# Masked softmax attention on one core: which operand of the last product is loaded and which streams

## The chip, the core and the metric

The kernel runs on one core of one Trainium2 chip. Times are device microseconds of an execution. The engines are TensorE (PE in the profile, its matrix loads PEld), VectorE (DVE), ScalarE (ACT), GpSimd (POOL) and SyncE (SP), which issues all transfers here. Each engine takes its instructions in the order written for it and waits for others by semaphores.

## The reference

```python
def reference(x, adj, L0_gnn_input, L0_gnn_weight):        # x (6144, 128), adj (6144, 6144) int32
    h = jnp.maximum(_layernorm(x, axis=-1), 0.0)
    ...
    anchor_adj = jnp.einsum('md,de,ne->mn', h, weight, input)      # input (6144, 128), weight (128, 128)
    scores = jnp.where(adj > 0, anchor_adj, NEG_PAD)
    atten = jax.nn.softmax(scores / TEMPERATURE, axis=1)
    return x + atten @ input
```

Here V stands for `input`. All is f32; the kernel computes with f16 pairs, a high part and a low part, and leaves out the product of two low parts.

## The kernel before

**Data that stays.** V is kept as two f16 arrays, `v_hi` and `v_lo`, 128 rows of V to a chunk of 128 columns (48 chunks). `ut_hi` and `ut_lo` hold weight times V, turned, against which the scores are taken.

**Pairs and slots.** The 6144 rows of x are worked off as 24 pairs (j) of two blocks of 128 rows (b). A pair has 24 slots (STEPS), so that slot G = 24 j + g runs through the kernel. In each slot TensorE makes 512 columns of scores, slots g = 0 to 11 for block 0, g = 12 to 23 for block 1: three products of 512 columns (lines 417 to 419), into one of two buffers of 1024 columns. Two slots make a unit of 1024 columns.

**From scores to probabilities.** VectorE makes the mask of a unit out of `adj` (line 690) and adds it to the scores with the running maximum (line 707), the latter in odd slots. TensorE may write the scores of a unit (slot 2n) only once the unit before the last (n - 2) has been read: `pe.wait_ge(masked_done, unit - 1)`. At the end of a block VectorE makes the bias of the exponential (lines 716 and 721), in slots 11 and 23. ScalarE takes the exponentials (line 553).

**Turning the probabilities.** For the last product the probabilities must be turned. The rows of both blocks are taken together, in tiles of 256 columns of adj, four to a unit. Tiles 0 and 1 are turned by TensorE (line 433), copied as f16 high part by ScalarE (`pt_hi`, line 534), and VectorE makes the low part (`pt_lo`, line 727): slots g = 0, 1, 4, 5, ... 20, 21 of a later pair. Tiles 2 and 3 are split by ScalarE and GpSimd (lines 545 and 363) and turned by transfers (`planes_t`).

**The product with V.** `multiply_tile` (lines 457 to 459) makes three products of 256 columns for each of a tile's two chunks. The part of V is the loaded matrix and the turned probabilities of both blocks stream, so that the result in `ps_out` has V's columns by partition and x's rows along it: it is turned. After the last tile of a pair ScalarE copies it (`copy_out_t`, line 560), TensorE turns it back (`turn_out`, line 472), and VectorE scales it by the inverse of the row sums, adds x (`finish`, line 742) and SyncE stores it. The inverse is made in `invert_sum` (lines 732 and 734), in slots 12 and 22.

**What sets the order.** There is no scheduler: each engine runs through the slots G, and a few constants say in which slot of which pair a step stands (`TURN`, `PV_PE`, `PV_DMA`, `COPY`, `TURN_OUT`, `FINISH`). The last product of pair j stands in slot 24 j + 58, its copy in 60, its turn in 62, its finish in 63, that is slot 15 of pair j + 2. Within a slot VectorE does mask, low part of a turned tile, masked scores with maximum and bias, finish, inverse sum, in this order.

Of the kernel before, what the change touches and what calls it, by code (L numbers as in the profile page):

```python
# [5 lines left out]
ALU = mybir.AluOpType  # L6
ACT = mybir.ActivationFunctionType
# [6 lines left out]
P = 128  # L14
# [24 lines left out]
def gnn_attention(nc, x, adj, inp, weight, out):  # L39
# [27 lines left out]
    TURN = STEPS + 4  # L67
    PV_PE = TURN + 3
    PV_DMA = STEPS + 11
    COPY = PV_DMA + PER_UNIT * UNITS + 1  # L70
    TURN_OUT = COPY + 2
    FINISH = TURN_OUT + 1
    Q_TURN = 18
    Q_SCALE = 19
    END = STEPS * PAIRS + FINISH + 1
# [45 lines left out]
    with ExitStack() as ctx:  # L121
        def sb(name, shape, dt):
            return ctx.enter_context(nc.sbuf_tensor(name, shape, dt))
# [4 lines left out]
        def sem(name):  # L128
            return ctx.enter_context(nc.semaphore(name))

        v_hi = sb("v_hi", [P, N], F16)
        v_lo = sb("v_lo", [P, N], F16)
        ut_hi = sb("ut_hi", [P, N], F16)
        ut_lo = sb("ut_lo", [P, N], F16)

# [36 lines left out]
        out_t = sb("out_t", [P, 2 * P], F32)  # L172
        out_sb = sb("out_sb", [P, 2, D], F32)

        ps_scores = psum("ps_scores", [P, 2, UNIT], F32)
# [46 lines left out]
        out_t_copied = sem("out_t_copied")  # L222
        out_turned = sem("out_turned")
        out_ready = sem("out_ready")

        block = ctx.enter_context(nc.Block())
# [1 line left out]

        vt = probs[:, VT_SLOT:VT_SLOT + UNITS, :].rearrange("p u n -> p (u n)")
        v_stage = probs[:, V_SLOT:V_SLOT + UNITS, :].rearrange("p u n -> p (u n)")  # L230

        def blocks_of(rows):

# [147 lines left out]
        def _(pe):  # L381
# [55 lines left out]
            def multiply_tile(j, u, a):  # L437
                p = place[j, u, a]
                if p == first_of[j] and j >= 2:
                    pe.wait_ge(out_ready, j - 1)  # L440
                if j == 0 and a == 0:
                    pe.wait_ge(v_lo_done, u + 1)
                if crosses(u, a):
                    d = dma_tile[j, u, a]
                    pe.wait_ge(planes_turned[d % PLANE_RING], 16 * (d // PLANE_RING + 1))
                    s, high, low = d % PLANE_RING, planes_t[:, :, 0], planes_t[:, :, 1]
                else:
                    t = pe_tile[j, u, a]
                    pe.wait_ge(pt_lo_done, t + 1)
                    s = t % PT_RING  # L450
                    high, low = (x.rearrange("p s c b m -> p s c (b m)") for x in (pt_hi, pt_lo))
                for c in range(CH_TILE):
                    ch = (PER_UNIT * u + a) * CH_TILE + c
                    v = slice(ch * P, (ch + 1) * P)
                    hi, lo = high[:, s, c, :], low[:, s, c, :]
                    acc = ps_out[:, j % 2, 0, :]
                    nc.tensor.matmul(acc, v_hi[:, v], hi, start=(p == first_of[j] and c == 0), stop=False)  # L457
                    nc.tensor.matmul(acc, v_lo[:, v], hi, start=False, stop=False)  # L458
                    last = nc.tensor.matmul(acc, v_hi[:, v], lo, start=False,  # L459
                                            stop=(p == last_of[j] and c == CH_TILE - 1))  # L460
                last.then_inc(pv_done, 1)

            def add_magnitudes():
# [1 line left out]
                pe.wait_ge(magnitude_ready, 2)  # L465
                nc.tensor.matmul(ps_scores[:, 0, BANK:BANK + 2], ones[:], magnitude[:], start=True, stop=True
                                 ).then_inc(bound_ready, 1)

            def turn_out(j):
                pe.wait_ge(out_t_copied, j + 1)  # L470
                for b in range(2):
                    last = nc.tensor.transpose(ps_out[:, j % 2, 1, b * P:(b + 1) * P], out_t[:, b * P:(b + 1) * P],  # L472
                                               ident[:])
                last.then_inc(out_turned, 1)

            def transpose_v(h):
                if h % 2 == 0:
# [16 lines left out]
            for G in range(END):  # L494
                j, g = divmod(G, STEPS)
                if j < PAIRS:
                    scores(j, g)
                if j == 0 and g + 2 < HALF:
                    project_v(g + 2)
                for a in range(PER_UNIT):  # L500
                    for jj, u in at(G, TURN + a, PER_UNIT, UNITS):
                        if not crosses(u, a):
                            turn_tile(jj, u, a)
                for a in range(PER_UNIT):
                    for jj, u in at(G, PV_PE + a, PER_UNIT, UNITS):
# [5 lines left out]
                for jj, _ in at(G, TURN_OUT, 1, 1):  # L511
                    turn_out(jj)
                if g == Q_TURN and j + 1 < PAIRS:
                    transpose_h(j + 1)

        @block.scalar
        def _(act):
# [35 lines left out]
                nc.scalar.activation(piece, piece, ACT.Exp, bias=exp_bias[:, b:b + 1], scale=1.0,  # L553
                                     accum_out=unit_sum[:, b, u:u + 1]).then_inc(exp_done[b], 1)

            def copy_out_t(j):
                act.wait_ge(pv_done, last_of[j] + 1)
                if j >= 1:
                    act.wait_ge(out_turned, j)
                nc.scalar.activation(out_t[:], ps_out[:, j % 2, 0, :], ACT.Copy, scale=v_unscale[:, 0:1]  # L560
                                     ).then_inc(out_t_copied, 1)
# [16 lines left out]

            def split_v(u):
                cols = slice(u * UNIT, (u + 1) * UNIT)  # L580
                nc.scalar.activation(v_hi[:, cols], v_stage[:, cols], ACT.Copy, scale=scale[:, 0:1]
                                     ).then_inc(v_hi_done, 1)

            copy_wt()
# [5 lines left out]
            for G in range(END):  # L590
                j, g = divmod(G, STEPS)
                if j == 0 and g + 2 < HALF:
                    split_ut(g + 2)
                for a in range(PER_UNIT):
                    for jj, u in at(G, TURN + a, PER_UNIT, UNITS):
                        if not crosses(u, a):
                            split_hi(jj, u, a)
                u, odd = divmod(G - SPLIT_V, 2)
                if odd == 0 and 0 <= u < UNITS:
                    split_v(u)  # L600
                for jj, u in at(G, EXP_B, PER_UNIT, UNITS):
# [7 lines left out]
                for jj, _ in at(G, COPY, 1, 1):  # L609
                    copy_out_t(jj)  # L610
                if g == Q_SCALE and j + 1 < PAIRS:
                    scale_h(j + 1)

        @block.vector
        def _(dve):
# [62 lines left out]

            def split_v(u):
                cols = slice(u * UNIT, (u + 1) * UNIT)  # L680
                dve.wait_ge(v_hi_done, u + 1)
                nc.vector.scalar_tensor_tensor(out=v_lo[:, cols], in0=v_stage[:, cols], scalar=scale[:, 0:1],
                                               in1=v_hi[:, cols], op0=ALU.mult, op1=ALU.subtract
                                               ).then_inc(v_lo_done, 1)

            def make_mask(n):
# [114 lines left out]
```

## Time and profile before

| | us |
|---|---|
| Median of 3 runs | 948.8 (947.59 to 949.55) |
| The profiled execution | 947.57 |
| Its span, first to last instruction | 945.7 |
| TensorE busy | 913.4 (97%) |
| VectorE busy | 814.0 (86%) |
| ScalarE busy | 712.9 (75%) |
| GpSimd busy | 517.2 (55%) |

Busy time is what an engine's instructions take, overlaps counted once. For TensorE the end of a product is modelled and products overlap, so how many products fit into a stretch is read from their starts.

### The profile page before, as it was taken

To read this page: it belongs to the slowest core of one execution; us is meant where nothing else is said; L and a number is where in the kernel's file an instruction comes from. 1 tells how busy PE (TensorE), PEld (TensorE's weight loads), DVE (VectorE), ACT (ScalarE), POOL (GpSimd) and SP (SyncE) were. 2 spreads that over 40 slices of the span, in tenths; PEclk is the share of its full clock that TensorE was granted. 3 is DMA by queue.
4 is the path that set the end of the run, shared out by engine and by line. 5 is a ranking of instruction groups with operands and counts; after the bars stand their busy time and mean duration, and the time that the engine had idled before them with its cause. 6 is when DMAs were issued, how large, how long until landed. Compare 5 with 4: busy or idle time off the path is not lost. (4 is left out here: it accounts for less than half of the span.)

```text
span 945.7 us, 19245 instructions
## 1 busy us (share of the span) xinstructions
PE 913.4 (97%) x6507; PEld 663.1 (70%) x6507; DVE 814.0 (86%) x1523; ACT 712.9 (75%) x1544; POOL 517.2 (55%) x798
## 2 busy tenths in 40 slices
PE   4859999999999999999999999999999999999997
PEld 3326777777777777777777777777777777777776
DVE  4899889889988888898898988888888988998863
ACT  4457778777777877777877777877777877777786
POOL 1117656556566466565565565664665655656444
PEclk9999999999999999999999999999999999999999
DMA  9569999999999999999999999999999999999856
GB/s 309 193 229 234 262 264 250 251 251 247 278 264 253 267 267 280 256 264 267 263 285 274 275 252 266 268 249 279 269 260 269 243 277 242 276 252 272 160 102 114
DMA packets 328752, 237.24 MB, mean 251 GB/s; under 512 B 306256, under 2 KB 315600, under 8 KB 316368
## 3 DMA queue, kind: packets, MB, share of 16 engines
q1 hardware_dynamic: 328656, 236.04, 101.7%
q8 instruction: 51, 0.84, 0.4%
q14 instruction: 45, 0.37, 0.1%
HBM read 157.35 MB, written 3.15 MB: 170 GB/s over the span
## 5 line engine op out<-in xcount | busy, mean ns | idle before, releaser
L363 POOL TENSOR_TENSOR planes<-probs,planes 128x256 f16<-128x256 f32 x576 | 416.1, 744 | 362.1 <-ACT planes L545 362.1
L707 DVE CUSTOM_DVE_ANT_0 probs<-ps_scores,adj_in,s_unscale 128x1024 f32<-128x1024 f32 x288 | 368.4, 1279 | 18.5 <-issue 0.9
L553 ACT ACTIVATE probs<-probs,exp_bias 128x1024 f32<-128x1024 f32 x288 | 331.9, 1152 | 15.9 <-DVE exp_bias L721 15.9
L534 ACT CAST pt_hi<-ps_pt 128x512 f16<-128x512 f32 x288 | 167.9, 583 | 183.3 <-PE ps_pt L433 181.8
L727 DVE TENSOR_TENSOR pt_lo<-ps_pt,pt_hi 128x512 f16<-128x512 f32 x288 | 197.6, 686 | 86.3 <-ACT pt_hi L534 85.4
L417 PE MATMUL ps_scores<-ut_hi,h_hi 128*128 128x512 f16 x576 | 219.0, 380 | 17.4 <-DVE unit_max L707 12.5
L419 PE MATMUL ps_scores<-ut_hi,h_lo 128*128 128x512 f16 x576 | 219.0, 380 | 0.0
L418 PE MATMUL ps_scores<-ut_lo,h_hi 128*128 128x512 f16 x576 | 218.8, 380 | 0.0
L690 DVE TENSOR_SCALAR adj_in<-adj_in 128x1024 f32<-128x1024 int32 x288 | 216.2, 751 | 0.0
L545 ACT CAST planes<-probs 128x256 f16<-128x256 f32 x576 | 203.3, 404 | 0.1
L433 PEld LDWEIGHTS ps_pt<-ident,probs 128*128 128x128 f32 x1152 | 144.2, 141 | 53.4 <-issue 0.7
L433 PE MATMUL ps_pt<-ident,probs 128*128 128x128 f32 x1152 | 173.7, 274 | 0.0
L457 PE MATMUL ps_out<-pt_hi,v_hi 128*128 128x256 f16 x576 | 157.0, 273 | 1.8 <-DVE pt_lo L727 1.7
L457 PE MATMUL ps_out<-planes_t,v_hi 128*128 128x256 f16 x576 | 157.0, 273 | 0.0
L458 PE MATMUL ps_out<-planes_t,v_lo 128*128 128x256 f16 x576 | 157.0, 273 | 0.0
L459 PE MATMUL ps_out<-planes_t,v_hi 128*128 128x256 f16 x576 | 157.0, 273 | 0.0
L459 PE MATMUL ps_out<-pt_lo,v_hi 128*128 128x256 f16 x576 | 157.0, 273 | 0.0
L458 PE MATMUL ps_out<-pt_hi,v_lo 128*128 128x256 f16 x576 | 157.0, 273 | 0.0
L419 PEld LDWEIGHTS ps_scores<-ut_hi,h_lo 128*128 128x128 f16 x576 | 56.5, 98 | 68.3 <-issue 0.6
L417 PEld LDWEIGHTS ps_scores<-ut_hi,h_hi 128*128 128x128 f16 x576 | 56.4, 98 | 36.4 <-DVE unit_max L707 14.8
L457 PEld LDWEIGHTS ps_out<-pt_hi,v_hi 128*128 128x128 f16 x576 | 56.3, 98 | 22.8 <-DVE pt_lo L727 2.3
L458 PEld LDWEIGHTS ps_out<-pt_hi,v_lo 128*128 128x128 f16 x576 | 56.4, 98 | 21.0
(67 smaller groups left out, 667.9 us busy)
## 6 DMA issues: line engine op xcount, KB each, us to landing
adj_in<-adj SPq DMA_DIRECT2D x96, 1536.0 KB, 7.3
planes_t<-planes SPq DMA_TRANSPOSE x288, 6.5
x_in<-x SPq DMA_DIRECT2D x6, 512.0 KB, 4.0
probs<-v SPq DMA_DIRECT2D x6, 512.0 KB, 6.7
y<-out_sb SPq DMA_DIRECT2D x24, 128.0 KB, 3.0
w_sb<-w SPq DMA_DIRECT2D x1, 64.0 KB, 3.5
```

The costliest lines, as they stand in the source:

```text
L363: last = nc.gpsimd.tensor_tensor(planes[:, s, 1, :, b, :], p, planes[:, s, 0, :, b, :], ALU.subtract)
L417: nc.tensor.matmul(dst, h_hi[:, j % 2, rows_of], ut_hi[:, cols], start=True, stop=False)
L418: nc.tensor.matmul(dst, h_hi[:, j % 2, rows_of], ut_lo[:, cols], start=False, stop=False)
L419: last = nc.tensor.matmul(dst, h_lo[:, j % 2, rows_of], ut_hi[:, cols], start=False, stop=True)
L433: last = nc.tensor.transpose(ps_pt[:, t % 2, c, b, :], probs[:, slot[j, b, u], col:col + P], ident[:])
L457: nc.tensor.matmul(acc, v_hi[:, v], hi, start=(p == first_of[j] and c == 0), stop=False)
L458: nc.tensor.matmul(acc, v_lo[:, v], hi, start=False, stop=False)
L459: last = nc.tensor.matmul(acc, v_hi[:, v], lo, start=False, stop=(p == last_of[j] and c == CH_TILE - 1))
L545: nc.scalar.copy(planes[:, s, 0, :, b, :], p).then_inc(plane_hi_done, 1)
L553: nc.scalar.activation(piece, piece, ACT.Exp, bias=exp_bias[:, b:b + 1], scale=1.0, accum_out=unit_sum[:, b, u:u + 1]).then_inc(exp_done[b ...
L690: nc.vector.tensor_scalar(adj_in[:, s, t, :].bitcast(F32), adj_in[:, s, t, :], 0.0, MASKED, ALU.is_le, ALU.mult).then_inc(mask_ready, 1)
L707: nc.vector.tensor_tensor_reduce(out=probs[:, slot[j, b, u], :], in0=ps_scores[:, n % 2, :], in1=adj_in[:, n // ADJ_UNITS % ADJ_RING, n % ...
```

## The change

The two operands of the last product change places. The turned probabilities of one block are the loaded matrix, the parts of V stream: with the high part of the probabilities both parts of V, which now lie side by side in `v_pair` (256 columns), with the low part the high part of V alone (128 columns). The result lies by rows of x. In `ps_out`, columns 0 to 127 of a block collect what has V's high part and columns 128 to 255 what has its low part. `copy_out_t` and `turn_out` are gone. VectorE's `finish` adds both halves in two steps, the factor `v_unscale` that the copy applied goes into the inverse of the sums as one more small operation, and `FINISH` becomes 24 j + 59, which is slot 11 of pair j + 2.

```diff
-    COPY = PV_DMA + PER_UNIT * UNITS + 1
-    TURN_OUT = COPY + 2
-    FINISH = TURN_OUT + 1
+    FINISH = PV_DMA + PER_UNIT * UNITS
...
-        v_hi = sb("v_hi", [P, N], F16)
-        v_lo = sb("v_lo", [P, N], F16)
+        v_pair = sb("v_pair", [P, N // P, 2, P], F16)
...
-                    hi, lo = high[:, s, c, :], low[:, s, c, :]
-                    acc = ps_out[:, j % 2, 0, :]
-                    nc.tensor.matmul(acc, v_hi[:, v], hi, start=(p == first_of[j] and c == 0), stop=False)
-                    nc.tensor.matmul(acc, v_lo[:, v], hi, start=False, stop=False)
-                    last = nc.tensor.matmul(acc, v_hi[:, v], lo, start=False,
-                                            stop=(p == last_of[j] and c == CH_TILE - 1))
+                    for b in range(2):
+                        rows_of = slice(b * P, (b + 1) * P)
+                        acc = ps_out[:, j % 2, b, :]
...
+                        nc.tensor.matmul(acc, high[:, s, c, rows_of], v_pair[:, ch].rearrange("p h d -> p (h d)"),
+                                         start=first, stop=False)
+                        last = nc.tensor.matmul(acc[:, :D], low[:, s, c, rows_of], v_pair[:, ch, 0, :],
+                                                start=False, stop=final)
...
-            def turn_out(j):
...
-            def copy_out_t(j):
...
-                nc.vector.reciprocal(inv_sum[:, j % 2, b:b + 1], row_sum[:, b:b + 1]).then_inc(inv_ready, 1)
+                nc.vector.reciprocal(plain_inv[:, b:b + 1], row_sum[:, b:b + 1]).then_inc(inverse_ready, 1)
+                dve.wait_ge(inverse_ready, 2 * j + b + 1)
+                nc.vector.tensor_scalar(inv_sum[:, j % 2, b:b + 1], plain_inv[:, b:b + 1], v_unscale[:, 0:1], None,
+                                        ALU.mult).then_inc(inv_ready, 1)
...
             def finish(j):
-                dve.wait_ge(out_turned, j + 1)
+
+                dve.wait_ge(pv_done, last_of[j] + 1)
                 dve.wait_ge(inv_ready, 2 * j + 2)
                 if j >= 1:
                     dve.wait_ge(out_stored, 16 * j)
                 for b in range(2):
                     last = nc.vector.scalar_tensor_tensor(
-                        out=out_sb[:, b, :], in0=ps_out[:, j % 2, 1, b * P:(b + 1) * P],
-                        scalar=inv_sum[:, j % 2, b:b + 1], in1=x_pair(j)[:, b, :], op0=ALU.mult, op1=ALU.add)
+                        out=half_out[:, b, :], in0=ps_out[:, j % 2, b, D:], scalar=inv_sum[:, j % 2, b:b + 1],
+                        in1=x_pair(j)[:, b, :], op0=ALU.mult, op1=ALU.add)
+                last.then_inc(half_ready, 1)
+                dve.wait_ge(half_ready, j + 1)
+                for b in range(2):
+                    last = nc.vector.scalar_tensor_tensor(
+                        out=out_sb[:, b, :], in0=ps_out[:, j % 2, b, :D], scalar=inv_sum[:, j % 2, b:b + 1],
+                        in1=half_out[:, b, :], op0=ALU.mult, op1=ALU.add)
                 last.then_inc(out_ready, 1)
```

VectorE's order before, from the bias of slot 11 to the finish in slot 15 (line 690 is a mask, the two rows of line 707 are one masked unit with its maximum):

```order
L721 TENSOR_SCALAR exp_bias<-neg_max 128x1
L690 TENSOR_SCALAR adj_in<-adj_in 128x1024
L727 TENSOR_TENSOR pt_lo<-ps_pt,pt_hi 128x512
L732 TENSOR_REDUCE row_sum<-unit_sum 128x1
L734 RECIPROCAL inv_sum<-row_sum 128x1
L727 TENSOR_TENSOR pt_lo<-ps_pt,pt_hi 128x512
L707 ISA probs,unit_max<-ps_scores,adj_in,s_unscale 128x1024
L707 ISA unit_max 128x1
L690 TENSOR_SCALAR adj_in<-adj_in 128x1024
L707 ISA probs,unit_max<-ps_scores,adj_in,s_unscale 128x1024
L707 ISA unit_max 128x1
L742 SCALAR_TENSOR_TENSOR out_sb<-ps_out,inv_sum,x_in 128x128 x2
```

The same place of the program after. Lines have moved: 708 is the bias, 677 a mask, 714 a low part, 719 to 723 the inverse of the sums, 694 a masked unit.

```order
L708 TENSOR_SCALAR exp_bias<-neg_max 128x1
L733 SCALAR_TENSOR_TENSOR half_out<-ps_out,inv_sum,x_in 128x128 x2
L739 SCALAR_TENSOR_TENSOR out_sb<-ps_out,inv_sum,half_out 128x128 x2
L677 TENSOR_SCALAR adj_in<-adj_in 128x1024
L714 TENSOR_TENSOR pt_lo<-ps_pt,pt_hi 128x512
L719 TENSOR_REDUCE row_sum<-unit_sum 128x1
L721 RECIPROCAL plain_inv<-row_sum 128x1
L723 TENSOR_SCALAR inv_sum<-plain_inv,v_unscale 128x1
L714 TENSOR_TENSOR pt_lo<-ps_pt,pt_hi 128x512
L694 ISA probs,unit_max<-ps_scores,adj_in,s_unscale 128x1024
L694 ISA unit_max 128x1
```

The finish, now lines 733 and 739, stands four rows of two operations ahead of where it did: between the bias and the mask of slot 12, and in front of the masked unit of slot 13.

TensorE's order before, slot 14, from the second chunk of a tile to the scores of the next slot:

```order
L457 MATMUL ps_out<-planes_t,v_hi 128x256
L458 MATMUL ps_out<-planes_t,v_lo 128x256
L459 MATMUL ps_out<-planes_t,v_hi 128x256
L472 MATMUL ps_out<-ident,out_t 128x128 x2
L417 MATMUL ps_scores<-ut_hi,h_hi 128x512
L418 MATMUL ps_scores<-ut_lo,h_hi 128x512
L419 MATMUL ps_scores<-ut_hi,h_lo 128x512
```

The same place after (lines 460 and 462 are the products with V, 418 to 420 the scores):

```order
L460 MATMUL ps_out<-v_pair,planes_t 128x256
L462 MATMUL ps_out<-v_pair,planes_t 128x128
L460 MATMUL ps_out<-v_pair,planes_t 128x256
L462 MATMUL ps_out<-v_pair,planes_t 128x128
L418 MATMUL ps_scores<-ut_hi,h_hi 128x512
L419 MATMUL ps_scores<-ut_lo,h_hi 128x512
L420 MATMUL ps_scores<-ut_hi,h_lo 128x512
```

A chunk has four products instead of three, two of them with 128 columns, and the turn of the result is not there.

## Rows read from the trace of the kernel before

**Rows 1.** Busy time by stretch: engine, us busy, instructions, TensorE's granted clock, DMA share, GB/s.

```profile
120.00:925.00 805.00, 803.29 (x5849) 592.71 (x5847) 708.51 (x1332) 628.86 (x1379) 464.97 (x708) 1.00 1.06 255
```

**Rows 2.** TensorE in order of time, slots 13 to 16: start us, us, instruction, count.

```profile
487.93 0.27 PE L457 MATMUL ps_out<-planes_t,v_hi 128*128 128x256 f16 x1
...
488.58 0.38 PE L417 MATMUL ps_scores<-ut_hi,h_hi 128*128 128x512 f16 x1
...
489.23 0.27 PE L457 MATMUL ps_out<-planes_t,v_hi 128*128 128x256 f16 x1
...
489.89 0.38 PE L472 MATMUL ps_out<-ident,out_t 128*128 128x128 f32 x2
...
491.41 0.38 PE L417 MATMUL ps_scores<-ut_hi,h_hi 128*128 128x512 f16 x1
```

**Rows 3.** VectorE in order of time, slots 9 to 17; in brackets idle before, releaser.

```profile
482.66 0.69 DVE L727 TENSOR_TENSOR pt_lo<-ps_pt,pt_hi 128x512 f16<-128x512 f32 x1 [0.96 <-ACT pt_hi L534]
...
484.47 1.21 DVE L690 TENSOR_SCALAR adj_in<-adj_in 128x1024 f32<-128x1024 int32 x1
...
487.33 0.15 DVE L721 TENSOR_SCALAR exp_bias<-neg_max 128x1 f32<-128x1 f32 x1
487.40 0.68 DVE L690 TENSOR_SCALAR adj_in<-adj_in 128x1024 f32<-128x1024 int32 x1
...
488.60 0.15 DVE L732 TENSOR_REDUCE row_sum<-unit_sum 128x1 f32<-128x6 f32 x1
488.78 0.16 DVE L734 RECIPROCAL inv_sum<-row_sum 128x1 f32<-128x1 f32 x1
488.99 0.69 DVE L727 TENSOR_TENSOR pt_lo<-ps_pt,pt_hi 128x512 f16<-128x512 f32 x1
...
490.80 0.08 DVE L707 DVE_READ_ACCUMULATOR2_ANT unit_max<- 128x1 f32 x1
...
492.83 0.61 DVE L742 SCALAR_TENSOR_TENSOR out_sb<-ps_out,inv_sum,x_in 128x128 f32<-128x128 f32 x2
493.35 0.69 DVE L690 TENSOR_SCALAR adj_in<-adj_in 128x1024 f32<-128x1024 int32 x1
...
495.05 0.69 DVE L727 TENSOR_TENSOR pt_lo<-ps_pt,pt_hi 128x512 f16<-128x512 f32 x1 [0.42 <-ACT pt_hi L534]
```

**Rows 4.** VectorE in order of time, eight pairs earlier.

```profile
195.30 0.08 DVE L707 DVE_READ_ACCUMULATOR2_ANT unit_max<- 128x1 f32 x1
```

**Rows 5.** TensorE in order of time, eight pairs earlier.

```profile
195.91 0.38 PE L417 MATMUL ps_scores<-ut_hi,h_hi 128*128 128x512 f16 x1
```

**Rows 6.** Groups of instructions: busy us, mean ns, idle before and releaser.

```profile
L433 PE MATMUL ps_pt<-ident,probs 128*128 128x128 f32 x1152 | 173.7, 274 | 0.0
...
L433 PEld LDWEIGHTS ps_pt<-ident,probs 128*128 128x128 f32 x1152 | 144.2, 141 | 53.4 <-issue 0.7
...
L457 PEld LDWEIGHTS ps_out<-pt_hi,v_hi 128*128 128x128 f16 x576 | 56.3, 98 | 22.8 <-DVE pt_lo L727 2.3 <-issue 1.1
```

**Rows 7.** TensorE in order of time, four turns of a tile.

```profile
500.10 0.60 PE L433 MATMUL ps_pt<-ident,probs 128*128 128x128 f32 x4
```

**Rows 8.** ScalarE in order of time, slot 13.

```profile
488.37 0.58 ACT L534 CAST pt_hi<-ps_pt 128x512 f16<-128x512 f32 x1
```

**Rows 9.** Groups of instructions: the finish on VectorE.

```profile
L742 DVE SCALAR_TENSOR_TENSOR out_sb<-ps_out,inv_sum,x_in 128x128 f32<-128x128 f32 x48 | 14.5, 344 | 4.9 <-PE ps_out L472 4.9
```

**Rows 10.** VectorE in order of time, slot 13 of the last pair.

```profile
895.34 0.69 DVE L727 TENSOR_TENSOR pt_lo<-ps_pt,pt_hi 128x512 f16<-128x512 f32 x1 [0.56 <-ACT pt_hi L534]
```

**Rows 11.** GpSimd in order of time, slots 10 and 11.

```profile
484.46 3.01 POOL L363 TENSOR_TENSOR planes<-probs,planes 128x256 f16<-128x256 f32 x4
```

**Rows 12.** TensorE in order of time, behind the last scores.

```profile
927.01 0.44 PE L472 MATMUL ps_out<-ident,out_t 128*128 128x128 f32 x2 [1.04 <-ACT out_t L560]
```

**Rows 13.** All engines in order of time, the end.

```profile
941.90 0.47 ACT L560 ACTIVATE out_t<-ps_out,v_unscale 128x256 f32<-128x256 f32 x1 [4.66 <-PE ps_out L459]
...
942.90 0.61 DVE L742 SCALAR_TENSOR_TENSOR out_sb<-ps_out,inv_sum,x_in 128x128 f32<-128x128 f32 x2 [4.93 <-PE ps_out L472]
```

More of the change, by code:

```diff
@@ L171, in gnn_attention @@
         inv_sum = sb("inv_sum", [P, 2, 2], F32)
-        out_t = sb("out_t", [P, 2 * P], F32)
+        plain_inv = sb("plain_inv", [P, 2], F32)
+        half_out = sb("half_out", [P, 2, D], F32)
         out_sb = sb("out_sb", [P, 2, D], F32)
@@ L221, in gnn_attention @@
         inv_ready = sem("inv_ready")
-        out_t_copied = sem("out_t_copied")
-        out_turned = sem("out_turned")
+        half_ready = sem("half_ready")
+        inverse_ready = sem("inverse_ready")
         out_ready = sem("out_ready")
@@ L230, in gnn_attention, with v_chunks @@
         v_stage = probs[:, V_SLOT:V_SLOT + UNITS, :].rearrange("p u n -> p (u n)")
+        def v_chunks(cols):
+            return v_stage[:, cols].rearrange("p (c d) -> p c d", d=P)
         def blocks_of(rows):
@@ L453, in multiply_tile @@
                     ch = (PER_UNIT * u + a) * CH_TILE + c
-                    v = slice(ch * P, (ch + 1) * P)
-                    hi, lo = high[:, s, c, :], low[:, s, c, :]
-                    acc = ps_out[:, j % 2, 0, :]
-                    nc.tensor.matmul(acc, v_hi[:, v], hi, start=(p == first_of[j] and c == 0), stop=False)
-                    nc.tensor.matmul(acc, v_lo[:, v], hi, start=False, stop=False)
-                    last = nc.tensor.matmul(acc, v_hi[:, v], lo, start=False,
-                                            stop=(p == last_of[j] and c == CH_TILE - 1))
+                    for b in range(2):
+                        rows_of = slice(b * P, (b + 1) * P)
+                        acc = ps_out[:, j % 2, b, :]
+                        first = p == first_of[j] and c == 0 and b == 0
+                        final = p == last_of[j] and c == CH_TILE - 1 and b == 1
+                        nc.tensor.matmul(acc, high[:, s, c, rows_of], v_pair[:, ch].rearrange("p h d -> p (h d)"),
+                                         start=first, stop=False)
+                        last = nc.tensor.matmul(acc[:, :D], low[:, s, c, rows_of], v_pair[:, ch, 0, :],
+                                                start=False, stop=final)
                 last.then_inc(pv_done, 1)
@@ L467, in add_magnitudes @@
                                  ).then_inc(bound_ready, 1)
-            def turn_out(j):
[L470 to L474, printed above, removed]
             def transpose_v(h):
@@ L510, in _ @@
                             multiply_tile(jj, u, a)
-                for jj, _ in at(G, TURN_OUT, 1, 1):
-                    turn_out(jj)
                 if g == Q_TURN and j + 1 < PAIRS:
@@ L554, in exponent @@
                                      accum_out=unit_sum[:, b, u:u + 1]).then_inc(exp_done[b], 1)
-            def copy_out_t(j):
[L557 to L561, printed above, removed]
             def copy_wt():
@@ L580, in split_v @@
                 cols = slice(u * UNIT, (u + 1) * UNIT)
-                nc.scalar.activation(v_hi[:, cols], v_stage[:, cols], ACT.Copy, scale=scale[:, 0:1]
+                chunks = slice(u * UNIT // P, (u + 1) * UNIT // P)
+                nc.scalar.activation(v_pair[:, chunks, 0, :], v_chunks(cols), ACT.Copy, scale=scale[:, 0:1]
                                      ).then_inc(v_hi_done, 1)
@@ L608, in _ @@
                             plane_hi(jj, u, a)
-                for jj, _ in at(G, COPY, 1, 1):
-                    copy_out_t(jj)
                 if g == Q_SCALE and j + 1 < PAIRS:
@@ L680, in split_v @@
                 cols = slice(u * UNIT, (u + 1) * UNIT)
+                chunks = slice(u * UNIT // P, (u + 1) * UNIT // P)
                 dve.wait_ge(v_hi_done, u + 1)
-                nc.vector.scalar_tensor_tensor(out=v_lo[:, cols], in0=v_stage[:, cols], scalar=scale[:, 0:1],
-                                               in1=v_hi[:, cols], op0=ALU.mult, op1=ALU.subtract
+                nc.vector.scalar_tensor_tensor(out=v_pair[:, chunks, 1, :], in0=v_chunks(cols), scalar=scale[:, 0:1],
+                                               in1=v_pair[:, chunks, 0, :], op0=ALU.mult, op1=ALU.subtract
                                                ).then_inc(v_lo_done, 1)
```

## The prediction

> **What bounds the kernel now.** I read three views. First the busy time by stretch: between 120 and 925 us TensorE is busy for 803.3 of 805 us at the full granted clock, VectorE for 708.5 and ScalarE for 628.9 [rows 1]. The reader should see that TensorE has no room there, so work added to it goes into the time one for one, while VectorE has 12% to spare on average. Second, TensorE in order of time, for one slot after another: the six products of a tile take from 487.93 to 488.58, the three scores of a slot from 488.58 to 489.23 [rows 2], back to back. So 256 columns cost 0.65/6 = 0.108 to 0.109 us and 512 columns 0.65/3 = 0.217 us from start to start. Third, VectorE in order of time around the same slots [rows 3]: an average of 88% hides that it works in convoys. It waits for ScalarE at slot 9 of a pair (0.96 us of idle ahead of the turned tile's low part at 482.66), and from there until 495.05 nothing is idle for more than a few hundredths. In that convoy lies slot 13's masked row: its piece ends at 490.80 + 0.08 = 490.88, and TensorE needs exactly this one for the scores of slot 16 (scores wait for the mask of two units before), which start at 491.41 [rows 2]. The slack of VectorE against TensorE is thus 0.53 us at that place. The same is seen eight pairs earlier: 195.30 + 0.08 = 195.38 against 195.91 [rows 4, 5]. So the kernel repeats itself exactly, every 36.94 us ((490.80 - 195.30) / 8), and what happens at one pair happens at 22 of them: the outputs of pairs 0 to 21 are finished while scores of a later pair are still to come.
>
> **The change on TensorE.** There are 6 x 576 products of 256 columns (one of the six groups is in [rows 6]), that is 1152 chunks of three. After: per chunk two of 256 columns and two of 128. The columns are the same, 768; the loads of the matrix go from three to four. No row shows a 128-column product in f16. From below: the step from 512 to 256 columns is 0.217 - 0.109 = 0.108, so a further 128 columns less are 0.054, and a product of 128 costs 0.109 - 0.054 = 0.055 us; I take 56 ns, as a fixed 2 ns seems to stay in each. From above the load could set the pace, because it now has only a 128-column product to hide behind. Its record is 98 ns in f16 [rows 6]. But the record does not all count: the f32 turns have loads of 141 ns, and four turns take 0.60 us with 0.273 for one of them, so they follow each other every (0.60 - 0.273)/3 = 0.109 us [rows 6, 7]. Their loads therefore reach at least 141 - 109 = 32 ns into their own product. If the same holds for f16, a load holds up its product for at most 98 - 32 = 66 ns. Bounds: 56 and 66 ns, with 98 (the whole record) as the far end. I take 56, since nothing says that the overlap of 32 is the most there can be.
>
> With 56: a chunk costs 2 x (109 + 56) = 330 instead of 327 ns, 1152 x 3 = +3.5 us. With 66: 2 x (109 + 66) = 350, 1152 x 23 = +26.5 us. With 98: 2 x (109 + 98) = 414, 1152 x 87 = +100 us.
>
> The Trainium skill (TensorE: Matmul & The Clock Gate, section Back-to-back issue gap) has a rule against this change: in a stream of load and product pairs it gives some 81 ns for each product of 128 columns, where a product by itself follows after 56. The sum by it would be 1152 x (2 x (109 + 81) - 327) = +61 us. It also gives 131 ns for 512 columns, which this trace contradicts with 217, so I don't take the 81 as my value; it stands beside a rival below.
>
> **The turn of the result.** Removed from TensorE: two turns per pair, at 489.89 [rows 2], 0.109 us each as the other turns, 0.22 together; 48 in all. Removed from ScalarE: one copy per pair. ScalarE is not late there in a way that counts: its high part at 488.37 ends at 488.95 [rows 8] and VectorE takes it at 488.99, but after the change VectorE comes there later anyway.
>
> **VectorE, which I think decides.** Two things change. (1) The finish of a pair has four operations instead of two, and the second two wait for the first two. A pair of them starts 0.26 apart and the next instruction stands 0.52 after the first (492.83 to 493.35) [rows 3], each 0.344 [rows 9]. The first two then cost 0.26 + 0.344 + 0.04 for the wait = 0.65 (a small operation and its dependent show 0.03 between them, 488.60 + 0.15 to 488.78 in [rows 3]); the last two 0.52. Sum 1.17 us. (2) As the copy and the turn are gone, the finish moves four slots ahead, from slot 15 to slot 11. There it stands straight behind the bias of the first row block (487.33) and ahead of mask 12 (487.40): inside the convoy that leads to slot 13's masked row. The inverse in slot 12 gets a third small operation; from the sum at 488.60 to the next low part takes 0.39 now, of which the last 0.1 waited for ScalarE (488.95), and 0.46 after: +0.07. So slot 13's masked row ends 1.17 + 0.07 = 1.24 us later with respect to TensorE. No idle lies in between that could take it up. The slack is 0.53, and a released product needs about 0.06 more after its releaser's end. TensorE stalls: 1.24 - 0.53 + 0.06 = 0.77 us per pair, ahead of the scores of slot 16. What stands behind that wait on TensorE is everything, since it works in order; ScalarE and VectorE then wait for its turned tiles. VectorE catches up by slot 17, where it already idles 0.42 us before [rows 3], and the next pair begins as now. In the last pair there are 0.56 us of idle inside the convoy [rows 10], so it stalls for 0.2.
>
> The price of this: 21 x 0.77 + 0.2 = 16.4 us. The turns that TensorE drops lie in slot 14, between the start of the convoy and the stall, so their 0.22 us are only waited away: no gain for 22 pairs. Likewise 7 of 24 slots of the products' extra cost (slots 9 to 15) vanish in the stall: 3.5 x 17/24 = 2.5 us stay.
>
> The store of the result moves with the finish in SyncE's queue, from slot 16 to slot 12, ahead of the adjacency load of slot 13. SyncE waits there for the finish and that load is issued about 1.2 us later than it could; it is needed 17 slots on, 17 x 36.94/24 = 26 us, so this costs nothing.
>
> What is unknown in it: the mask of slot 10 took 1.21 us instead of 0.68 [rows 3], while GpSimd worked without a break from 484.46 to 487.47 [rows 11]. Mask 12 moves from 487.40 to 488.57, and may meet GpSimd too: up to +0.53 more per pair (+12 us in all). Or the second two operations follow as tightly as unrelated ones, -0.12 (-3 us).
>
> **The two ends.** In the first 70 us products play no part. At the end the copy and turn of pair 22 made TensorE wait 1.04 us and took 0.22 [rows 12]. For the last pair, 941.90 (copy) to 942.90 (finish) goes, 1.00 us [rows 13], and the finish gets 1.17 + 0.1 instead of 0.61: +0.65. Sum: -1.04 - 0.22 - 1.00 + 0.65 = -1.6 us.
>
> **Sum.** 16.4 + 2.5 - 1.6 = +17.3 us against the profiled execution's own 947.57, which is 964.9; the median of the runs is 1.2 above it, 948.8, which makes 966.1. Leaning a little to GpSimd's side I say 967.
>
> **The rivals.** (a) The stall comes, and loads of 66 ns too. The loads add 23 ns per chunk; 17 of 24 parts count beside the stall: 26.5 x 17/24 = 18.8. Sum 16.4 + 18.8 - 1.6 = +33.6, so 982. For it: the load has half the cover that it has now. Against: nothing shows a load gating. (b) The load gates with more of its record, 66 to 98 ns, and TensorE is slow throughout. At 98, seven slots get 100/24 x 7/24 = 1.22 us longer, more than the stall of 0.77, which is gone; the removed turns now count, 22 x 0.22 = 4.8. Sum +100 - 4.8 - 1.6 = +94, so 1042. Halfway, at 82, TensorE has 1152 x 55 = +63 us more, and it is 16.4 + 63 x 17/24 - 1.6 = +59, so 1008. For it: the record of a load is 98 ns; against: the f32 turns. The 81 ns of the Trainium skill (same page and section) would be this halfway case. (c) The other side: no stall. If VectorE has the 1.24 us hidden, because ScalarE's missing copy lets the whole convoy start earlier, or because the slack is met elsewhere, only TensorE's own work counts: 3.5 - 4.8 - 1.6 = -2.9, so 945.9. Its place is slot 13's masked row, and it is decided at an addition of 0.53 - 0.06 = 0.47 us to the convoy. Against: the finish alone, without any wait, costs 1.04 there. For: the slack is known from one execution, and a start of the convoy 0.8 us earlier would suffice; it begins after a wait for ScalarE at slot 9, though, and the copy goes only in slot 12. (d) A partial stall, of up to 0.2 us per pair: 22 x 0.2 + 2.5 - 1.6 = +5.3, so 946 to 954. A measurement of this kernel can tell about 0.2% (1.9 us) from no change, so (c) sits just outside of it.
>
> **How the numbers follow.** The forecast (stall, 56 ns; 955 to 978) 0.57; (a) 0.17; (b) 0.10; (c) 0.12; (d) 0.04. Faster by over 0.2%: 0.09, most of (c). Within 0.2%: 0.06, the rest of (c) and half of (d). Slower: 0.85. The range must leave out no more than 2 in 10: the forecast and (a) hold 0.74, and (d) with the nearer half of (b), to 1005, brings it to 0.83: 952 to 1005.
>
> **What would show it.** In the trace after: scores in every pair from the third on with an idle of TensorE of some 0.8 us ahead of slot 16, released by VectorE's masked row, 22 times; four operations between the bias and mask 12, about 1.17 us; a start-to-start of 56 ns behind each 128-column product; a period per pair of 37.8 us instead of 36.94. If products of 128 columns are followed after 66 ns or more, the step on the loads failed; if TensorE shows no idle at slot 16, the step on VectorE's convoy did, and the time is at or under 950.

## The result and the profile after

The changed kernel takes 967.39 us (median of 4 runs, 967.01 to 967.46) against 949.15 us (947.59 to 949.55): slower, at 1.0197 of the time before (95% interval 1.0184 to 1.021). The profiled execution took 967.41 us, 19.8 us more than that of before. Busy time on the profile's page, us, share of the span and instructions:

```profile
PE 914.0 (95%) x7611; PEld 672.6 (70%) x7611; DVE 840.4 (87%) x1619; ACT 708.6 (73%) x1520; POOL 521.1 (54%) x798
```

and the busy time of the steady stretch (TensorE, its loads, VectorE, ScalarE, GpSimd, then the granted clock):

```profile
120.00:925.00 805.00, 786.84 (x6673) 586.11 (x6672) 722.42 (x1400) 607.88 (x1318) 459.35 (x693) 1.00 1.08 253
```

TensorE, which was busy for 803.3 of these 805 us [rows 1], now is for 786.8 at the same full clock: 16.5 us of idle are new in this stretch. The list of waits says for what (us in all, times, longest); before, the first of these rows had 12.5 us in 10 times and the second was not there:

```profile
PE ps_scores L418 <- DVE unit_max L694: 32.0, 33, 2.1
...
ACT probs L547 <- DVE row_sum L719: 14.5, 22, 0.7
```

The same slots as in [rows 2], TensorE in order of time, then the same instruction eight pairs earlier:

```profile
499.03 0.27 PE L460 MATMUL ps_out<-v_pair,planes_t 128*128 128x256 f16 x1
499.14 0.22 PE L462 MATMUL ps_out<-v_pair,planes_t 128*128 128x128 f16 x1
...
499.69 0.38 PE L418 MATMUL ps_scores<-ut_hi,h_hi 128*128 128x512 f16 x1
...
500.94 0.22 PE L462 MATMUL ps_out<-v_pair,pt_lo 128*128 128x128 f16 x1
502.01 0.39 PE L418 MATMUL ps_scores<-ut_hi,h_hi 128*128 128x512 f16 x1 [0.85 <-DVE unit_max L694]
```

```profile
199.07 0.39 PE L418 MATMUL ps_scores<-ut_hi,h_hi 128*128 128x512 f16 x1 [0.85 <-DVE unit_max L694]
```

Two things are to be seen. The next product starts 0.11 us behind one of 256 columns and 0.056 behind one of 128, and eight of them lie from 499.03 to 499.69; they took 0.66 us, as the six of before did from 489.23 to 489.89 [rows 2]. And the last product ahead of slot 16 starts at 500.94, so the scores could start at 501.00, but start at 502.01: 1.01 us late. (The row's 0.85 is less, as an idle time counts from the modelled end of the product before.) In 20 pairs the delay is 1.01 us, in the two others 0.99 and 0.52, and no other slot of these pairs is late by over 0.01. The pairs are (502.01 - 199.07)/8 = 37.87 us apart, where they were 36.94.

VectorE over the same slots, to be held against [rows 3]:

```profile
492.44 0.69 DVE L714 TENSOR_TENSOR pt_lo<-ps_pt,pt_hi 128x512 f16<-128x512 f32 x1 [0.98 <-ACT pt_hi L528]
...
497.08 0.15 DVE L708 TENSOR_SCALAR exp_bias<-neg_max 128x1 f32<-128x1 f32 x1
497.19 0.61 DVE L733 SCALAR_TENSOR_TENSOR half_out<-ps_out,inv_sum,x_in 128x128 f32<-128x128 f32 x2
497.83 0.61 DVE L739 SCALAR_TENSOR_TENSOR out_sb<-ps_out,inv_sum,half_out 128x128 f32<-128x128 f32 x2
498.36 0.68 DVE L677 TENSOR_SCALAR adj_in<-adj_in 128x1024 f32<-128x1024 int32 x1
...
499.56 0.15 DVE L719 TENSOR_REDUCE row_sum<-unit_sum 128x1 f32<-128x6 f32 x1
499.74 0.16 DVE L721 RECIPROCAL plain_inv<-row_sum 128x1 f32<-128x1 f32 x1
499.94 0.21 DVE L723 TENSOR_SCALAR inv_sum<-plain_inv,v_unscale 128x1 f32<-128x1 f32 x1
500.07 0.68 DVE L714 TENSOR_TENSOR pt_lo<-ps_pt,pt_hi 128x512 f16<-128x512 f32 x1
...
501.87 0.09 DVE L694 DVE_READ_ACCUMULATOR2_ANT unit_max<- 128x1 f32 x1
...
505.67 0.69 DVE L714 TENSOR_TENSOR pt_lo<-ps_pt,pt_hi 128x512 f16<-128x512 f32 x1 [0.40 <-ACT pt_hi L528]
```

The masked unit of slot 13 ends at 501.87 + 0.09 = 501.96, and TensorE starts 0.05 later. From the bias to that end it is now 4.88 us (497.08 to 501.96), it was 3.55 (487.33 to 490.88). Of the 1.33 more, the finish has 1.17 (497.19 to 498.36), the third operation of the inverse 0.12 (sum to low part 0.51 instead of 0.39), and 0.04 stand between bias and finish. Between 492.44 and 505.67, where a wait for ScalarE is found again as before, VectorE waits for no other engine; its gaps there are at most 0.13 us, between a mask and the masked unit that needs it.

### The profile page after: what moved, and what is told of

It reads as the page before. It is cut to its first block and busy times, and to the rows that moved or that the text cites. A ratio compares the mean times of both kernels' runs of the same rounds, so it can differ in the third digit from the quotient of the medians.

```text
span 965.5 us, 21502 instructions
## 1 busy us (share of the span) xinstructions
PE 914.0 (95%) x7611; PEld 672.6 (70%) x7611; DVE 840.4 (87%) x1619; ACT 708.6 (73%) x1520; POOL 521.1 (54%) x798
## 5 line engine op out<-in xcount | busy, mean ns | idle before, releaser
L547 ACT ACTIVATE probs<-probs,exp_bias 128x1024 f32<-128x1024 f32 x288 | 331.6, 1151 | 34.3 <-DVE exp_bias L708 19.8
L460 PE MATMUL ps_out<-v_pair,pt_hi 128*128 128x256 f16 x1152 | 221.0, 273 | 2.5 <-DVE pt_lo L714 2.5
L460 PE MATMUL ps_out<-v_pair,planes_t 128*128 128x256 f16 x1152 | 220.0, 273 | 0.0
L462 PE MATMUL ps_out<-v_pair,pt_lo 128*128 128x128 f16 x1152 | 205.6, 219 | 0.0
L462 PE MATMUL ps_out<-v_pair,planes_t 128*128 128x128 f16 x1152 | 205.1, 219 | 0.0
L460 PEld LDWEIGHTS ps_out<-v_pair,pt_hi 128*128 128x128 f16 x1152 | 112.7, 98 | 30.5 <-DVE pt_lo L714 3.3
L460 PEld LDWEIGHTS ps_out<-v_pair,planes_t 128*128 128x128 f16 x1152 | 112.7, 98 | 25.8
L462 PEld LDWEIGHTS ps_out<-v_pair,pt_lo 128*128 128x128 f16 x1152 | 112.7, 98 | 17.6
L462 PEld LDWEIGHTS ps_out<-v_pair,planes_t 128*128 128x128 f16 x1152 | 112.7, 98 | 17.5
```

The source lines that it names most:

```text
L460: nc.tensor.matmul(acc, high[:, s, c, rows_of], v_pair[:, ch].rearrange("p h d -> p (h d)"), start=first, stop=False)
L462: last = nc.tensor.matmul(acc[:, :D], low[:, s, c, rows_of], v_pair[:, ch, 0, :], start=False, stop=final)
```

## The experiments

All times are medians; each kernel was timed together with the kernel before, at 948.5 to 948.8 us. Line numbers differ by a few between them.

**The finish back in slot 15.**

```diff
-    FINISH = PV_DMA + PER_UNIT * UNITS
+    FINISH = PV_DMA + PER_UNIT * UNITS + 4
```

> The changed kernel with its finish put back into slot 15 of pair j + 2 (FINISH four slots later), nothing else. Theory A (the place of the finish in VectorE's order makes TensorE stall at slot 16): the 22 stalls of 1.01 us go, 967.4 - 21 x 1.01 - 0.5 = 945.7 us; the period of a pair is 36.84 us (36.94 + 48 x 0.0025 - 0.22). Rival B (it is the amount of VectorE's work, wherever it stands): the four operations then delay the masked unit of slot 17, the stall moves to slot 20 and the time stays above 958. Rival C (128-column products cost more than the 56 ns read from their starts, somewhere else): it stays above 950 without a stall.

Measured: 949.58 us, 1.0015 of before (1.0006 to 1.0023). The stall at slot 16 is gone in every pair; so the place of the finish is worth 17.8 us of the 18.2. B was right in small: VectorE's row of slot 17 is now late for slot 20,

```profile
492.39 0.08 DVE L694 DVE_READ_ACCUMULATOR2_ANT unit_max<- 128x1 f32 x1
492.39 1.18 DVE L677 TENSOR_SCALAR adj_in<-adj_in 128x1024 f32<-128x1024 int32 x1
493.70 1.29 DVE L694 CUSTOM_DVE_ANT_0 probs<-ps_scores,adj_in,s_unscale 128x1024 f32<-128x1024 f32 x1
...
499.08 0.08 DVE L694 DVE_READ_ACCUMULATOR2_ANT unit_max<- 128x1 f32 x1
```

```profile
499.00 0.22 PE L462 MATMUL ps_out<-v_pair,pt_lo 128*128 128x128 f16 x1
499.22 0.39 PE L418 MATMUL ps_scores<-ut_hi,h_hi 128*128 128x512 f16 x1
```

it ends at 499.16, the scores start at 499.22 instead of 499.06, 0.17 us late and this in each of 21 pairs, all but the last (3.5 us of 949.6 - 945.7 = 3.9). The pair takes 37.02 us. I had looked for no stall, because 0.42 us of idle were in sight [rows 3], and 0.77 us of slack between slot 17's masked unit and the scores of slot 20 in the trace of before. What took them is read further down, from the finish in slots 14 and 13.

**Two operations, and six, in slot 11.** The first leaves out what V's low part adds:

```diff
-                for b in range(2):
-                    last = nc.vector.scalar_tensor_tensor(
-                        out=half_out[:, b, :], in0=ps_out[:, j % 2, b, D:], scalar=inv_sum[:, j % 2, b:b + 1],
-                        in1=x_pair(j)[:, b, :], op0=ALU.mult, op1=ALU.add)
-                last.then_inc(half_ready, 1)
-                dve.wait_ge(half_ready, j + 1)
...
-                        in1=half_out[:, b, :], op0=ALU.mult, op1=ALU.add)
+                        in1=x_pair(j)[:, b, :], op0=ALU.mult, op1=ALU.add)
```

> The changed kernel with the finish in slot 11, but without its first two operations and the wait for them, 0.65 us less work at that place; the result lacks what V's low part adds. Theory A: the stall shrinks from 1.01 to 0.36 us per pair, so 967.4 - 22 x 0.65 = 953.1 us. Rival B' (the finish stalls by something else than its length, such as its wait for TensorE's last product): within 2 us of 967.

The second writes two results more, which nobody reads:

```diff
+                for b in range(2):
+                    last = nc.vector.scalar_tensor_tensor(
+                        out=more_out[:, b, :], in0=ps_out[:, j % 2, b, D:], scalar=inv_sum[:, j % 2, b:b + 1],
+                        in1=x_pair(j)[:, b, :], op0=ALU.mult, op1=ALU.add)
                 last.then_inc(half_ready, 1)
```

> The changed kernel with two more operations of the finish's kind in slot 11, 0.52 us more work there. Theory A: each goes through one for one, 22 x 0.52 = 11.5, so 978.9 us, the stall at slot 16 being 1.53 us. Rival (VectorE or ScalarE make some of it up elsewhere): less than half of it, under 973.

Measured: 953.34 us and 980.43 us (1.0052, 1.004 to 1.0064; 1.0335, 1.0322 to 1.0348). TensorE ahead of slot 16, with two operations and then with six:

```profile
494.54 0.22 PE L462 MATMUL ps_out<-v_pair,pt_lo 128*128 128x128 f16 x1
494.96 0.39 PE L418 MATMUL ps_scores<-ut_hi,h_hi 128*128 128x512 f16 x1 [0.21 <-DVE unit_max L694]
```

```profile
546.21 0.22 PE L463 MATMUL ps_out<-v_pair,pt_lo 128*128 128x128 f16 x1
547.80 0.39 PE L419 MATMUL ps_scores<-ut_hi,h_hi 128*128 128x512 f16 x1 [1.37 <-DVE unit_max L695]
```

With two, the scores start 0.36 us late (494.96 instead of 494.60), as expected; with six the delay is 1.53 here (547.80 instead of 546.27) and 1.54 in most pairs. The pairs take 37.23, 37.87 and 38.40 us with two, four and six operations: 0.64 and 0.53 us apart, within 0.01 of what these operations and their wait take on VectorE (0.65 and 0.52). Here all of it passes through to the end. The six come out 1.5 us above the expectation although the pair's time is as expected. In the profiled execution (981.32 us) one pair is 0.5 us longer than the others, and the start, up to the first scores of the third pair, is 1.0 us longer than in the changed kernel (98.94 against 97.92 us); the cause of either stays open.

**Four idle operations in the kernel before.**

```diff
+            def burden(j):
+                for b in range(4):
+                    nc.vector.scalar_tensor_tensor(
+                        out=spare[:, b, :], in0=x_pair(j)[:, 0, :],
+                        scalar=inv_sum[:, j % 2, 0:1], in1=x_pair(j)[:, 1, :], op0=ALU.mult, op1=ALU.add)
...
+                for jj, _ in at(G, FINISH - 4, 1, 1):
+                    burden(jj)
```

> The kernel before, with four operations of the finish's kind and size (128 x 128, into a tile that nobody reads, their inputs from SBUF) in VectorE's slot 11, and none of the change. Theory A (the stall comes from 1.2 us of work at that place, and not from the swapped operands): four independent ones take about 4 x 0.26 = 1.04 us, so the stall ahead of slot 16 is 1.04 - 0.53 + 0.06 = 0.57 us in 21 pairs, and the time 948.5 + 12 = 960.5 us. Rival (the stall needs the swapped products): 948.5.

Measured: 957.43 us, 1.0099 of before (1.0086 to 1.0112). The stall comes without any swapped product, so the rival is out:

```profile
492.62 1.13 DVE L750 SCALAR_TENSOR_TENSOR spare<-x_in,inv_sum 128x128 f32<-128x128 f32 x4
493.66 0.69 DVE L691 TENSOR_SCALAR adj_in<-adj_in 128x1024 f32<-128x1024 int32 x1
...
495.05 0.16 DVE L735 RECIPROCAL inv_sum<-row_sum 128x1 f32<-128x1 f32 x1
495.13 0.67 DVE L728 TENSOR_TENSOR pt_lo<-ps_pt,pt_hi 128x512 f16<-128x512 f32 x1
...
496.92 0.08 DVE L708 DVE_READ_ACCUMULATOR2_ANT unit_max<- 128x1 f32 x1
```

```profile
496.50 0.27 PE L460 MATMUL ps_out<-pt_lo,v_hi 128*128 128x256 f16 x1
497.06 0.39 PE L418 MATMUL ps_scores<-ut_hi,h_hi 128*128 128x512 f16 x1 [0.28 <-DVE unit_max L708]
```

The four took the 1.04 us (492.62 to 493.66), but the stall is 0.45 us (497.06 instead of 496.61), not 0.57. The missing 0.12 is seen at the low part of slot 13: it starts 0.08 behind the reciprocal, at 495.13, where it stood 0.21 behind it before (488.78, 488.99 in [rows 3]), waiting for ScalarE. That bit of the convoy was hidden idle.

**Products of 128 columns alone.** The finish stands in slot 15 and has two operations, as all parts now add up in the same 128 columns; the products change so:

```diff
-                        nc.tensor.matmul(acc, high[:, s, c, rows_of], v_pair[:, ch].rearrange("p h d -> p (h d)"),
-                                         start=first, stop=False)
+                        nc.tensor.matmul(acc[:, :D], high[:, s, c, rows_of], v_pair[:, ch, 0, :],
+                                         start=first, stop=False)
+                        nc.tensor.matmul(acc[:, :D], high[:, s, c, rows_of], v_pair[:, ch, 1, :],
+                                         start=False, stop=False)
```

> As the first kernel of this series (finish in slot 15), but V's two parts stream apart: per chunk six products of 128 columns and six loads in place of four and four, and the finish has two operations again. Theory L0 (a load of 98 ns never holds up a product behind one of 128 columns, even in a row): 56 ns each, a chunk 6 x 56 = 335 against 330 ns, 1152 x 5 = +5.8, so 951.5 us. Rival L1 (two loads in a row behind short products do gate, at 66 ns or more): 6 x 66 = 396, +76 us, so over 1020. Rival L2 (issue of instructions gates: twelve instructions in 335 ns): likewise well over 960.

Measured: 951.85 us, 1.0038 (1.0026 to 1.005). TensorE, a tile of two chunks:

```profile
492.92 0.22 PE L460 MATMUL ps_out<-v_pair,pt_hi 128*128 128x128 f16 x1
492.97 0.22 PE L462 MATMUL ps_out<-v_pair,pt_hi 128*128 128x128 f16 x1
...
493.58 0.38 PE L418 MATMUL ps_scores<-ut_hi,h_hi 128*128 128x512 f16 x1
```

Twelve products with twelve loads between 492.92 and 493.58: 55 to 56 ns each, L0. The pair takes 37.084 us, 0.24 above the 36.844 of a pair without a stall, which is 2 chunks x 24 tiles x 5 ns. A finish of two operations in slot 15 leaves no stall.

**The finish in slot 17.**

```diff
-    FINISH = PV_DMA + PER_UNIT * UNITS
-    Q_TURN = 18
-    Q_SCALE = 19
+    FINISH = PV_DMA + PER_UNIT * UNITS + 6
+    Q_TURN = 20
+    Q_SCALE = 21
```

> The changed kernel with its finish in slot 17, behind the masked unit of that slot, and the turn of the next pair's h two slots later (slot 20 in place of 18, its scaling in 21 in place of 19), since it waits for the finish. Theory A: the 1.17 us of the finish then fall where VectorE idles 0.4 to 0.9 us ahead of the next turned tile and where a masked unit has 0.55 to 2.2 us of slack, so no stall of TensorE is left in a pair: the period is 36.84 us and the time 945.9 us, 3.5 us less than with the finish in slot 15 (where the trace shows 0.17 us of stall at slot 20, 22 times). Rival: h's low part, which GpSimd now makes in slot 22, comes late for the scores of the next pair; then TensorE waits at slot 0 and the time is over 949.

Measured: 952.27 us, 1.0045 (1.003 to 1.006): theory A missed by 6.4 us, and the rival's place, slot 0, has no stall either. TensorE stands still for 0.19 to 0.20 us ahead of slot 4, in 22 pairs. VectorE's bias of slot 23 is late there, and ScalarE's wait for it in the whole list went from 19.8 us (finish in slot 14) to 25.8; its next high part stands behind that exponential, then come the low part and masked unit of slot 1, which slot 4 needs. These stalls are 4.3 us in all. Another 0.9 us lies at the end of the profiled execution: from the last scores to the last product it takes 33.74 us, and 32.80 with the finish in slot 14. The remaining 1.2 us stay open. The cause is read from one trace and was not tried apart.

**The finish in slots 14, 13 and 12.** The edit is + 3, + 2 and + 1 on the same line.

> The changed kernel with its finish in slot 14. Theory A in its strict form: VectorE has no idle between the low part of slot 9 and that of slot 17, so inside this convoy only the order against the masked units counts. Slot 13's masked unit is ahead of the finish as with slot 15, so no stall at slot 16; the masked unit of slot 15 comes 1.17 us later, with 1.98 us of slack; that of slot 17 as late as before: 0.17 us of stall at slot 20, 949.6 us as with slot 15. Rival (slots count by themselves): in between, 955 or more.

> The changed kernel with its finish in slot 13, straight behind the masked unit of slot 13 and ahead of the mask of slot 14. Theory H (slot 14 is 0.2 us better than slot 15 because the finish there stands between a mask and the masked unit that waits for it, and fills the wait): in slot 13 it doesn't stand there, so the stall of 0.17 us at slot 20 is back and the time is 949.5 us. Rival (any place behind the masked unit of slot 13 and ahead of that of slot 15 is as good): 945.6 us.

> The changed kernel with its finish in slot 12, behind the mask and the low part of that slot, still ahead of the masked unit of slot 13. Theory A: what counts is that it is ahead of that unit, so the stall at slot 16 is as with slot 11, 1.0 us per pair, 967.4 us. Rival (each slot later gives part of it back): 950 to 964.

Measured: slot 14, 945.57 us, 0.9974 of before (0.9963 to 0.9984); slot 13, 945.53 us, 0.9969 (0.9957 to 0.9981); slot 12, 967.32 us, 1.0197 (1.0183 to 1.0211). The border lies where theory A puts it, between slots 12 and 13, with 22 us across one masked unit: slot 12 has the stall at slot 16 again, 0.97 us. But the 0.17 us at slot 20 came back neither in slot 14, as A in its strict form wanted, nor in slot 13, as H did. Both have a pair of 36.844 us, without any stall. VectorE with the finish in slot 14, and TensorE at its slot 20:

```profile
490.35 0.08 DVE L694 DVE_READ_ACCUMULATOR2_ANT unit_max<- 128x1 f32 x1
490.35 1.19 DVE L677 TENSOR_SCALAR adj_in<-adj_in 128x1024 f32<-128x1024 int32 x1
491.47 0.59 DVE L733 SCALAR_TENSOR_TENSOR half_out<-ps_out,inv_sum,x_in 128x128 f32<-128x128 f32 x2
...
492.62 1.27 DVE L694 CUSTOM_DVE_ANT_0 probs<-ps_scores,adj_in,s_unscale 128x1024 f32<-128x1024 f32 x1
...
496.83 0.08 DVE L694 DVE_READ_ACCUMULATOR2_ANT unit_max<- 128x1 f32 x1
```

```profile
496.96 0.22 PE L462 MATMUL ps_out<-v_pair,pt_lo 128*128 128x128 f16 x1
497.02 0.38 PE L418 MATMUL ps_scores<-ut_hi,h_hi 128*128 128x512 f16 x1
```

and VectorE with the finish in slot 13, then GpSimd there, then GpSimd with the finish in slot 15:

```profile
490.04 0.08 DVE L694 DVE_READ_ACCUMULATOR2_ANT unit_max<- 128x1 f32 x1
...
491.21 0.68 DVE L677 TENSOR_SCALAR adj_in<-adj_in 128x1024 f32<-128x1024 int32 x1
492.02 1.28 DVE L694 CUSTOM_DVE_ANT_0 probs<-ps_scores,adj_in,s_unscale 128x1024 f32<-128x1024 f32 x1
...
496.23 0.09 DVE L694 DVE_READ_ACCUMULATOR2_ANT unit_max<- 128x1 f32 x1
```

```profile
490.00 1.30 POOL L364 TENSOR_TENSOR planes<-probs,planes 128x256 f16<-128x256 f32 x2 [0.44 <-ACT planes L539]
```

```profile
492.36 1.74 POOL L364 TENSOR_TENSOR planes<-probs,planes 128x256 f16<-128x256 f32 x2 [0.44 <-ACT planes L539]
```

From the end of slot 13's masked unit to that of slot 17's it takes 6.69 us with the finish in slot 15 (492.47 to 499.16), 6.48 in slot 14 (490.43 to 496.91), 6.20 in slot 13 (490.12 to 496.32), with the same instructions. Slot 14 saves 0.2 at the handover: a masked unit behind its own mask starts 1.31 us after that mask's start (492.39, 493.70), while the finish behind it starts after 1.12 (490.35, 491.47). Slot 13 has the handover gap (491.21 + 0.68 to 492.02), but its mask took 0.68 us and not 1.18: it began 0.09 us before GpSimd's work ended (490.00 to 491.30), while in slot 15's kernel the mask at 492.39 lay wholly inside it (492.36 to 494.10). In the kernel before, the same mask began 0.27 us ahead of GpSimd:

```profile
490.80 0.69 DVE L690 TENSOR_SCALAR adj_in<-adj_in 128x1024 f32<-128x1024 int32 x1
```

```profile
491.07 1.57 POOL L363 TENSOR_TENSOR planes<-probs,planes 128x256 f16<-128x256 f32 x2 [0.44 <-ACT planes L545]
```

There the mask took 0.69 us and GpSimd's two operations 1.57 instead of 1.30. So in slot 15's kernel the convoy has, beside the 0.65 us that the finish grew, 0.49 us from a mask that came 0.03 us behind GpSimd instead of ahead of it. This is what took the idle and the slack that I had counted on at slot 20, and a shift of some 0.3 us between the two engines decides it. It is read from the traces; no kernel moved GpSimd's work by itself.

The Trainium skill (SBUF — State Buffer, section Who interferes with whom) says that VectorE and GpSimd share one pair of ports, which `tensor_scalar` can take in its fast form, and that the one then shuts the other out for a whole instruction. The traces agree: the mask is a `tensor_scalar`, and the engine that comes second is the one that waits. The mask behind GpSimd takes 1.18 us instead of 0.68, and GpSimd's two operations behind the mask take 1.57 instead of 1.30.

## Why the prediction was right, and where it was off

**The place and the mechanism** were right: a stall of TensorE ahead of slot 16, 22 times, released by VectorE's masked unit, from a finish that had moved into the convoy of slots 9 to 17. The finish was costed at 1.17 us and took 1.17. That this is the cause is shown by four kernels: taking the finish past slot 13's unit takes the stall away, less or more of it shifts the stall by its own length, and the same work in the kernel before makes it too.

**The loads** were right: 56 ns for a product of 128 columns, the lower bound. The far ends of 66 and 98 ns, and with them rivals (a) and (b), are out. The rule of the Trainium skill (TensorE: Matmul & The Clock Gate, section Back-to-back issue gap) of 81 ns for a stream of load and product pairs doesn't hold here, by the row on four and on six products per chunk; its 56 ns for a product by itself is what the stream shows.

**Terms that were mis-sized.** The third operation of the inverse lengthened the convoy by 0.12 us, not 0.07: the low part starts 0.33 us behind the reciprocal (499.74, 500.07), while 0.08 is enough without that operation (495.05, 495.13 with the four idle ones), so it costs 0.25, of which the wait for ScalarE had covered 0.13. And 0.04 stand ahead of the finish: 1.33 instead of 1.24. With a slack of 0.53 and a start 0.05 behind the release, that is 0.85 per pair instead of 0.77; with the products' own cost outside the stall (17/24 of 48 x 2.5 ns = 0.085) it gives the 0.93 us by which the pair grew (37.87 - 36.94). The idle itself is larger: to the 0.85 come the two turns, 0.22 us, that TensorE now waits away, less 0.035 for what its products take more between slots 9 and 15. That makes 1.03, and 1.01 was measured, where the prediction looked for some 0.8: it said rightly that the turns would bring nothing, but left them out of the idle. The last pair, where the stall was taken at 0.2, has 0.52 of idle for the same reasons. The ends were taken at -1.6 us and brought some -0.6. The part for the last pair is right:

```profile
961.76 0.22 PE L462 MATMUL ps_out<-v_pair,planes_t 128*128 128x128 f16 x1
962.02 0.61 DVE L733 SCALAR_TENSOR_TENSOR half_out<-ps_out,inv_sum,x_in 128x128 f32<-128x128 f32 x2 [3.97 <-PE ps_out L462]
962.66 0.61 DVE L739 SCALAR_TENSOR_TENSOR out_sb<-ps_out,inv_sum,half_out 128x128 f32<-128x128 f32 x2
```

From the last product's start to the end of the finish it is 1.51 us (961.76 to 963.27), it was 1.92 (941.59 to 943.51). But behind the last scores the wait for pair 22's copy (1.04 us) turned into waits for the low parts of turned tiles, 0.24 and 0.34 us in the trace after: from the last scores to the last product it is 32.80 us, it was 32.96. There the step failed that a wait of TensorE, once removed, is a gain; it wasn't TensorE that set the pace. So the sum of +17.3 us stands against 19.8 measured between the profiled executions. Of the 2.5 us between them the stall has 22 x 0.08 = 1.8 and the ends 1.0, while the products' own part was 2.9 x 17/24 = 2.0 and not 2.5. That 967 came so near to 967.39 owes something to chance: 0.9 was added for GpSimd, and 1.2 for the distance of the median to the profiled execution, which was nil for the changed kernel (967.41 and 967.39). In its chances the rest of (c) and half of (d) make 0.05, not 0.06.

**Rival (c)**, no stall, is what the change would have been with the finish in slot 13 or 14: its 945.9 us stands against 945.5 measured (between the profiled executions it is -2.0 us, 945.55 against 947.57, for -2.9). So both sums came within 1 to 3 us, and which of them applied hung on one constant.

**Not foreseen:** ScalarE's exponentials of a block also wait for the row sum of the inverse, which stands behind the finish: 0.66 us, 22 times (14.5 us in all). With six operations it grew to 26.7 us. No cost of it is seen: VectorE's stall and the products make up the whole growth of the pair, as worked out above.

## What to carry to other kernels

An engine that is busy for 88% can have very little slack at one place, here 0.53 us of a pair's 36.94: look for the stretch in which it never idles and for what the bound engine takes from that stretch, and put movable work behind that, not ahead. When a step becomes possible earlier, it need not be done earlier; here the finish four slots earlier (11 instead of 15) cost 17.8 us, and only two slots earlier (13) it gained 4. Where an order is written by hand, trying the few slots around a step is cheap, since meetings with another engine (the masks and GpSimd) shift by tenths of a microsecond and can't be read from the order.

## What the runs showed of the hardware that was not expected

- A load that takes 98 ns in the record hides behind a product of 128 columns whose successor starts 56 ns later, twelve in a row; so its recorded time reaches at least 42 ns into its own product. The row of such loads in the kernel with products of 128 columns alone, with count, busy us and mean ns:

```profile
L462 PEld LDWEIGHTS ps_out<-v_pair,pt_hi 128*128 128x128 f16 x1152 | 112.8, 98 | 17.6
```

- Twelve loads and twelve products took 0.66 us, 28 ns per instruction, so instructions can be issued at least that fast.
- The same mask takes 0.68 us alone and 1.18 us when it starts 0.03 us behind an operation of GpSimd. When it starts 0.27 us ahead of GpSimd it keeps its 0.69 us, and GpSimd's two operations take 1.57 us instead of 1.30.
